# One input of VectorE's 500-column operations moved to PSUM in a four-layer graph network

### Which function is being tuned?

```python
# L0, GIN
agg = jax.ops.segment_sum(h[src], dst, num_segments=h.shape[0])
...
# L1, equivariant
ss, vs = s1[senders], v1[senders]
m_s_tp = jnp.einsum('emi,ei->em', vs, yv) * INV_SQRT3
...
S = jax.ops.segment_sum(m_s, receivers, num_segments=n) * inv
V = jax.ops.segment_sum(m_v.reshape(m_v.shape[0], -1), receivers, num_segments=n)...
...
# L2, attention
att = jnp.einsum('ehd,ehd->eh', q, k) / jnp.sqrt(jnp.float32(HEAD_DIM))
exp_att = jnp.exp(jnp.clip(att, -10.0, 10.0))
...
out = jax.ops.segment_sum(weighted_v, rows, num_segments=num_nodes)
...
# L3, GAT, three times
alpha = jax.nn.leaky_relu(al_s[s] + al_d[d] + al_e, 0.2)
amax = jax.ops.segment_max(alpha, d, num_segments=n)
ex = jnp.exp(alpha - amax[d])
denom = jax.ops.segment_sum(ex, d, num_segments=n)
out = jax.ops.segment_sum(h[s] * coef[:, None], d, num_segments=n)
```

### What was edited?

Long VectorE operations of the message stages get one of their two tensor inputs from PSUM. The ramp is copied to a PSUM bank at the start of each stage and read there. In GAT, `gat_source` is computed twice, to SBUF and to PSUM, and `mask` reads the one in PSUM; ScalarE writes its exponentials to PSUM, and `weigh` reads them there. In attention the products are written to PSUM, so the sums over them read PSUM; the exponentials are copied to PSUM by a new step, and the message product reads that copy. The skip products of the equivariant layer share the banks of `sums`.

```diff
@@ -490,10 +490,10 @@
 
-def one_hots(dve, m, onehot, place):
+def one_hots(dve, ramp, onehot, place):
 
     return dve.tensor_tensor(
-        onehot, m.ramp[:, 1:1 + LANES].unsqueeze(1).to_broadcast([SLOTS, GROUP, LANES]),
+        onehot, ramp[:, 0:LANES].unsqueeze(1).to_broadcast([SLOTS, GROUP, LANES]),
         place.to_broadcast([SLOTS, GROUP, LANES]), ALU.is_equal)
...
@@ -537,12 +537,12 @@
 
-def match_stage(dve, m, onehot, places, ready, used_by, ring=RING):
+def match_stage(dve, ramp, onehot, places, ready, used_by, ring=RING):
 
     def stage(k, s, used):
         dve.wait_ge(used_by, free(k, ring))
         dve.nop(nofuse=True)
-        one_hots(dve, m, onehot[:, s], places(k)).then_inc(ready, 1)
+        one_hots(dve, ramp, onehot[:, s], places(k)).then_inc(ready, 1)
     return stage
...
@@ -674,6 +676,8 @@
             dve.memset(m.acc[:, :, 0:D], 0.0).then_inc(cleared, 1)
+            dve.tensor_copy(ramp[:, 0:LANES], m.ramp[:, 1:1 + LANES]).then_inc(ramp_ready, 1)
+            dve.wait_ge(ramp_ready, 1)
             chain = Chain(dve, base_step)
...
@@ -683,7 +687,7 @@
                                                       added)
-            in_steps(dve, GROUPS, [(0, match_stage(dve, m, onehot, receiver_places(m), onehot_ready, summed)),
+            in_steps(dve, GROUPS, [(0, match_stage(dve, ramp, onehot, receiver_places(m), onehot_ready, summed)),
                                    (1, read_first), (1, read_second), (1, add)])
...
@@ -1056,7 +1060,6 @@
         species = ph.sbuf("species", [LANES, BLOCKS])
-        skip_bank = ph.psum("skip_bank", [LANES, 2, 512])
         gathered = software_dma_sems(nc, m, ph, DEEP)
...
@@ -1079,6 +1082,9 @@
         sums = ph.psum("sums", [128, 2, GROUP_PAIRS, 2 * D])
+        skip_bank = sums[0:LANES, :, :, :].rearrange("p s q f -> p s (q f)")
+        ramp = ph.psum("ramp", [128, 512])
+        ramp_ready = ph.sem("ramp_ready")
         block = ph.block()
...
@@ -1367,12 +1375,16 @@
         turned = ph.sbuf("turned", [LANES, RING, GROUP, SLOTS])
-        product = ph.sbuf("product", [SLOTS, 2, GROUP, D])
         score = ph.sbuf("score", [SLOTS, 2, GROUP, HEADS])
         message = ph.sbuf("message", [SLOTS, RING, GROUP, wide])
         turned_bank = ph.psum("turned_bank", [128, GROUP, SLOTS])
         query_bank = ph.psum("query_bank", [128, 2, GROUP, D])
         sums = ph.psum("sums", [128, 2, 512])
+        product = ph.psum("product", [128, 2, GROUP, D])
+        own = ph.psum("own", [128, 512])
+        raw = own[:, 128:128 + 2 * GROUP * HEADS].rearrange("p (s j h) -> p s j h", s=2, j=GROUP)
+        factors = own[:, 256:256 + RING * GROUP * HEADS].rearrange("p (s j h) -> p s j h", s=RING, j=GROUP)
+        ramp_ready, factors_ready = ph.sem("ramp_ready"), ph.sem("factors_ready")
         block = ph.block()
...
@@ -1439,8 +1451,10 @@
             dve.memset(m.acc[:, :, 0:wide], 0.0).then_inc(cleared, 1)
+            dve.tensor_copy(own[:, 0:LANES], m.ramp[:, 1:1 + LANES]).then_inc(ramp_ready, 1)
             dve.wait_ge(cleared, 1)
-            for s in (onehot_ready, product_ready, score_ready, clipped, messages_ready, first_added, added):
+            dve.wait_ge(ramp_ready, 1)
+            for s in (factors_ready, onehot_ready, product_ready, score_ready, clipped, messages_ready, first_added, added):
                 dve.sem_inc(s, CREDIT)
...
@@ -1455,32 +1469,37 @@
 
+                dve.tensor_reduce(raw[:, s % 2, :, :],
+                                  product[:, s % 2, :, :].rearrange("p j (h c) -> p j h c", h=HEADS), AX.X, ALU.add)\
+                    .then_inc(score_ready, 1)
+
+            def clip(k, s, used):
+
+                dve.wait_ge(score_ready, made(k))
+                dve.nop(nofuse=True)
                 dve.wait_ge(exp_ready, free(k, 2))
                 dve.nop(nofuse=True)
-                dve.tensor_reduce(score[:, s % 2, :, :],
-                                  product[:, s % 2, :, :].rearrange("p j (h c) -> p j h c", h=HEADS), AX.X, ALU.add)\
-                    .then_inc(score_ready, 1)
-
-            def clip(k, s, used):
-
-                dve.wait_ge(score_ready, made(k))
+                dve.tensor_scalar(score[:, s % 2, :, :], raw[:, s % 2, :, :], -10.0 * HEAD ** 0.5,
+                                  10.0 * HEAD ** 0.5, ALU.max, ALU.min).then_inc(clipped, 1)
+
+            def take_factors(k, s, used):
+                dve.wait_ge(exp_ready, made(k))
                 dve.nop(nofuse=True)
-                dve.tensor_scalar(score[:, s % 2, :, :], score[:, s % 2, :, :], -10.0 * HEAD ** 0.5,
-                                  10.0 * HEAD ** 0.5, ALU.max, ALU.min).then_inc(clipped, 1)
+                dve.tensor_copy(factors[:, s, :, :], message[:, s, :, D:wide]).then_inc(factors_ready, 1)
 
             def messages(k, s, used):
-                dve.wait_ge(exp_ready, made(k))
+                dve.wait_ge(factors_ready, made(k))
                 dve.nop(nofuse=True)
                 dve.tensor_tensor(message[:, s, :, 0:D].rearrange("p j (h c) -> p j h c", h=HEADS),
                                   rows[:, s, :, D:2 * D].rearrange("p j (h c) -> p j h c", h=HEADS),
-                                  message[:, s, :, D:wide].unsqueeze(3).to_broadcast([SLOTS, GROUP, HEADS, HEAD]),
+                                  factors[:, s, :, :].unsqueeze(3).to_broadcast([SLOTS, GROUP, HEADS, HEAD]),
                                   ALU.mult).then_inc(messages_ready, 1)
 
             read_first, read_second, add = add_stages(dve, m, m.sender_block, wide, sums_of_pair, summed, first_added,
                                                       added)
             in_steps(dve, GROUPS, [
-                (5, read_first), (3, multiply), (5, read_second), (4, messages), (3, scores), (5, add),
-                (1, match_stage(dve, m, onehot, sender_places(m), onehot_ready, summed)), (3, clip)])
+                (4, take_factors), (5, read_first), (3, multiply), (5, read_second), (4, messages), (3, scores), (5, add),
+                (1, match_stage(dve, own, onehot, sender_places(m), onehot_ready, summed)), (3, clip)])
 
...
@@ -1771,6 +1790,9 @@
         sums = ph.psum("sums", [128, 2, 512])
+        own = ph.psum("own", [128, 512])
+        source_again = own[:, 128:128 + RING * GROUP].rearrange("p (s j) -> p s j", s=RING)
+        weight_bank = ph.psum("weight_bank", [128, 512])
         block = ph.block()
...
@@ -1799,7 +1821,8 @@
                 act.wait_ge(shift_ready, made(k))
-                act.activation(weight[:, s % 2, :], weight[:, s % 2, :], ACT.Exp).then_inc(exp_ready, 1)
+                act.wait_ge(weighted_ready, free(k, 1))
+                act.activation(weight_bank[:, 0:GROUP], weight[:, s % 2, :], ACT.Exp).then_inc(exp_ready, 1)
 
...
@@ -1869,7 +1892,8 @@
             dve.memset(m.top[:, :], FAR).then_inc(cleared, 1)
-            dve.wait_ge(cleared, 4)
+            dve.tensor_copy(own[:, 0:LANES], m.ramp[:, 1:1 + LANES]).then_inc(cleared, 1)
+            dve.wait_ge(cleared, 5)
             for s in (other_ready, source_ready, masked_ready, found, with_al_d, found_alpha, top_ready, first_drop,
...
@@ -1882,22 +1906,23 @@
                 dve.tensor_tensor(
-                    other[:, s, :, :], m.ramp[:, 1:1 + LANES].unsqueeze(1).to_broadcast([SLOTS, GROUP, LANES]),
+                    other[:, s, :, :], own[:, 0:LANES].unsqueeze(1).to_broadcast([SLOTS, GROUP, LANES]),
                     m.record[:, ds(k * GROUP, GROUP), 1:2].to_broadcast([SLOTS, GROUP, LANES]), ALU.not_equal)\
                     .then_inc(other_ready, 1)
 
             def sources(k, s, used):
 
                 wait(gathered[s], used * (16 * GROUP) + 16 * GROUP)
-                dve.tensor_tensor(source[:, s % RING, :], rows[:, s, :, D + 1],
-                                  m.edge_logit[:, m.layer, ds(k * GROUP, GROUP)], ALU.add).then_inc(source_ready, 1)
+                logits = m.edge_logit[:, m.layer, ds(k * GROUP, GROUP)]
+                dve.tensor_tensor(source[:, s % RING, :], rows[:, s, :, D + 1], logits, ALU.add)
+                dve.tensor_tensor(source_again[:, s % RING, :], rows[:, s, :, D + 1], logits, ALU.add).then_inc(source_ready, 1)
 
             def mask(k, s, used):
 
                 wait(source_ready, made(k))
                 wait(masked_turned, free(k, 2))
                 dve.scalar_tensor_tensor(masked[:, s % 2, :, :], other[:, s, :, :], FAR,
-                                         source[:, s % RING, :].unsqueeze(2).to_broadcast([SLOTS, GROUP, LANES]),
+                                         source_again[:, s % RING, :].unsqueeze(2).to_broadcast([SLOTS, GROUP, LANES]),
                                          ALU.mult, ALU.add).then_inc(masked_ready, 1)
...
@@ -1952,7 +1977,7 @@
                 dve.scalar_tensor_tensor(weighted[:, s % 2, :, :], other[:, s, :, :], 0.0,
-                                         weight[:, s % 2, :].unsqueeze(2).to_broadcast([SLOTS, GROUP, LANES]),
```

(19 more changed lines are left out.)

### What does the profiler show before the change?

How to read it: one execution, slowest core, us unless ns; L and a number is a source line. 1 busy time by engine, 2 the same in 40 slices (tenths; PEclk the granted TensorE clock), 3 DMA queues, 4 the chain that set the end, 5 groups by cost and what they waited for, 6 DMA issues and landing times. The chain is left out here.

```text
span 8603.5 us, 148948 instructions
## 1 busy us (share of the span) xinstructions
PE 5772.3 (67%) x27495; PEld 4543.6 (53%) x27496; DVE 5470.9 (64%) x17354; ACT 1709.8 (20%) x7425; POOL 6003.7 (70%) x5788
## 2 busy tenths in 40 slices
PE   0499404444478888667677477788678778688886
PEld 0133103333334444445555367777577777588876
DVE  9999502222277777556666667776577776677776
ACT  0000000000111111112222123333233333233333
POOL 4888767777647777257777377777477777477774
PEclk9999755555578877578888667776677777666666
DMA  1000011112311111223333322222322223122223
GB/s 67 5 5 5 6 51 49 52 52 52 43 37 51 52 51 51 21 85 98 99 98 101 49 50 50 49 50 49 38 50 50 50 50 48 40 49 49 49 49 38
DMA packets 230761, 428.76 MB, mean 50 GB/s; under 512 B 99015, under 2 KB 136228, under 8 KB 229668
## 3 DMA queue, kind: packets, MB, share of 16 engines
q0 software_dynamic: 198080, 391.01, 19.9%
q1 hardware_dynamic: 32211, 31.52, 1.1%
q10 hardware_dynamic: 144, 3.41, 0.1%
HBM read 401.07 MB, written 24.49 MB: 49 GB/s over the span
## 5 line engine op out<-in xcount | busy, mean ns | idle before, releaser
L513 POOL DMA_INDIRECT gat_rows<-gat_table,gat_index x2496 | 2625.4, 1052 | 1074.1 <-issue 744.8
L513 POOL DMA_INDIRECT attention_rows<-attention_table,attention_index x832 | 844.6, 1015 | 450.7 <-issue 252.8
L351 POOL DMA_INDIRECT edges_by_receiver<-record,index x781 | 921.9, 1180 | 314.7 <-issue 237.8
L575 PE MATMUL gat_sums<-gat_rows,gat_weighted 128*125 128x129 f32 x4992 | 1070.0, 384 | 19.6 <-DVE gat_weighted L1954 11.6
L575 PE MATMUL gin_sums<-gin_rows,gin_onehot 128*125 128x128 f32 x1664 | 429.2, 439 | 949.9 <-DMA gin_rows<-in_x,gin_index 609.4
L513 POOL DMA_INDIRECT equivariant_rows<-equivariant_table,equivariant_index x832 | 814.8, 979 | 358.1 <-issue 242.5
L1837 PE MATMUL gat_turned_bank<-ident,gat_other 128*125 128x128 f32 x2496 | 598.3, 378 | 670.5 <-DVE gat_other L1884 666.6
L575 PEld LDWEIGHTS gat_sums<-gat_rows,gat_weighted 128*125 128x125 f32 x4992 | 982.0, 290 | 70.5 <-DVE gat_weighted L1954 68.6
L513 POOL DMA_INDIRECT gin_rows<-in_x,gin_index x832 | 787.3, 946 | 291.6 <-issue 238.9
L575 PEld LDWEIGHTS gin_sums<-gin_rows,gin_onehot 128*125 128x125 f32 x1664 | 368.0, 326 | 1011.2 <-DMA gin_rows<-in_x,gin_index 669.9
L1853 PEld LDWEIGHTS gat_terms_bank<-node_terms,gat_turned 125*128 125x128 f32 x4992 | 848.2, 255 | 0.0
(11 more groups left out here) (357 smaller groups left out, 10589.7 us busy)
## 6 DMA issues: line engine op xcount, KB each, us to landing
gat_rows<-gat_table,gat_index POOLq DMA_INDIRECT x2496, 2.6
gin_rows<-in_x,gin_index POOLq DMA_INDIRECT x832, 2.5
equivariant_rows<-equivariant_table,equivariant_index POOLq DMA_INDIRECT x832, 2.5
attention_rows<-attention_table,attention_index POOLq DMA_INDIRECT x832
edges_by_receiver<-record,index POOLq DMA_INDIRECT x782
records<-edges_by_receiver SPq DMA_DIRECT2D x1, 6656.0 KB, 18.4
gat_table<-h SPq DMA_DIRECT2D x6, 571.3 KB
edges_by_receiver<-records SPq DMA_DIRECT2D x1, 3328.0 KB, 21.2
```

The source lines that it names most:

```text
L351: pool.indirect_dma_start(out=table[:, :], out_offset=bass.IndirectOffsetOnAxis(ap=index[:, k % 2, c:c + 1], axis=0), in_=record[:, k % 2, ...
L513: pool.indirect_dma_start(out=rows[:, j, :], out_offset=None, in_=table, in_offset=bass.IndirectOffsetOnAxis(ap=index[:, j:j + 1], axis=0))\
L575: last = pe.matmul(sums_of_pair(s % 2, j // PAIR), left(j), right(j), start=j % PAIR == 0, stop=j % PAIR == PAIR - 1)
```

### How long did it take before?

| | |
|---|---|
| median of three runs | 8623.12 us (8607.89 to 8623.18) |
| profiled execution: time, span | 8604.8 us, 8603.5 us |
| granted TensorE clock, mean | 0.72 |
| GpSimd busy | 6003.7 us (70%) |
| TensorE matmuls busy | 5772.3 us (67%) |
| VectorE busy | 5470.9 us (64%) |
| ScalarE busy | 1709.8 us (20%) |
| DMA | 49 GB/s from and to HBM over the span |

### What was expected?

GpSimd's gathers in the message stages were taken as the bound. Gains of 265 us in GAT, 57 in attention and 10 in the equivariant layer make 332, less a tenth 300: 8623 - 300 = 8323 us, range 8265 to 8410.

### Faster or slower?

New time over old: 0.9612, so faster.

The kernel takes 8282.36 us (median of four runs, 8279.68 to 8298.03) against 8616.33 us before (four runs): a ratio of 0.9612, with a 95% interval of 0.9598 to 0.9626, or 334 us less. In 13 further runs of the kernel before, made beside the experiments, its median was 8602.63 us, by which the gain is 320 us; the two profiled executions differ by 325 us. The profiled execution after took 8279.68 us, its span is 8278.5 us.

What follows compares the result with a forecast made beforehand.

Steps and rivals of the forecast that it cites:

- What sets the pace: Message stages: GpSimd is the limit, four gathers per group, each about 0.95 us of work plus 0.30 us of issue time.
- What holds the gathers: GAT timeline: a gather starting inside a 500-column VectorE operation with two SBUF inputs stays until its end, 1.16 for 0.95 us.
- The sizes: Gather excess over 946 ns that goes: 265 us in GAT, 57 us in attention.
- The tenth taken off: Message stages: 332 us of gain cut to 300 us for small operations that keep two SBUF inputs.
- The low end of the range: Whole kernel: 8265 us, all of the gathers' excess gone.
- The equivariant layer: Its gathers' excess is 27 us; 10 us counted as gain, since its 384-column products stay in SBUF.
- The price: GAT: second `gat_source`, 163 ns per group, fits VectorE's 1.47 us idle, leaving about 0.9; attention's copy and chain also under slack.
- The way it could have ended slower: Any long VectorE operation holds GpSimd back, nothing gained, 102 us of added work on the path: 8725 us; slower 0.02.

### Why was the prediction right in its direction and size, and where a step missed?

The main cause: a VectorE operation with both tensor inputs in SBUF holds back an indirect gather that GpSimd starts meanwhile, and in the message stages GpSimd's issue of gathers is the path. Reading one input from PSUM took the mean GAT gather from 1,052 to 944 ns and the kernel from 8616.33 to 8282.36 us. With the second inputs of the two-input operations (the ramps, source logits, exponentials and attention factors) read from SBUF again, and all added work kept, the kernel took 8593.27 us and the gather 1,047 ns.

- **What sets the pace.** The prediction took GpSimd, at 0.95 us of work and 0.30 us of issue time per gather, as the limit, and reckoned all excess over it as time on the path. Right, before and after: one gather in 1.36 us became one in 1.24 us, which is 0.94 and 0.30, and GAT's stage lost 262.6 us of the 270 us that its gathers lost. It said that there is almost no other wait and named only the 744.8 us of issue time; GpSimd's idle time ahead of GAT's gathers has 329.3 us of waits for the index besides. In the message stages of the three layers those come to 3.0, 6.1 and 3.4 us, so nearly all of them lie between the stages, and the step holds.
- **What holds the gathers.** The prediction took a gather that starts while VectorE works on an operation with two SBUF inputs to be held until it is over, and read this from one gather. The cause is right. The experiments separate it from length alone: two extra 500-column comparisons per group in GIN (1.27 us the pair) cost 34 us more with both inputs in SBUF (8320.36 us) than with one in PSUM (8286.34 us), at a granted clock of 0.50 from 1265 to 2320 us in both. One thing is less than the prediction had it: not all of the operation's rest is lost, but 0.12 us less, in the mean of 183 gathers of the kernel before. The Trainium skill, "SBUF — State Buffer", section "Who interferes with whom", says that "a DVE instruction with two SBUF inputs contends with a GpSimd instruction that reads SBUF"; the gathers' index tile lies there, and the traces agree, with a gather of 1.17 us beside the comparisons with two SBUF inputs and one of 0.94 beside those with one. That it is the reading of the index that waits is not shown by a run. The same section infers that `tensor_tensor` does not stall the making of descriptors; GIN's gathers were held by it all the same, 990 against 944 ns in the mean of the two versions, and the measurement decides.
- **The sizes.** Attention was put at 57 us and its stage gave 56.0; GAT at 265 and gave 262.6.
- **The tenth taken off, a miss.** The prediction kept a tenth of the excess (about 32 us) for the small operations that still have two inputs in SBUF, such as sums of 4 columns. They cost nothing: the longest of 2,496 GAT gathers is 965 ns. A gather loses what is left of an operation less some 0.13 us, and the small ones last 0.15 to 0.22 us in all, so hardly anything is left to lose. Without the tenth the terms add up to 332 us, which looks like the 334 us measured, but that is in part luck: the four message stages together gave 317 us, 15 us lie in an unchanged stretch between the equivariant layer and attention whose length differs from kernel to kernel (183.4 to 198.5 us), and against the later runs of the kernel before the whole gain is 320 us. The low end of the range, 8265 us, was called all of the excess gone; by the prediction's own terms that is 8623 - 332 = 8291 us, and the kernel measured 8282.36.
- **The equivariant layer, a miss.** It was put at 10 us; its mean gather went from 979 to 983 ns and its stage grew by 3 us. Three more kernels with the same code in that stage have 974, 976 and 979 ns, so the change gave nothing that can be told from this spread. With the comparison reading SBUF again the mean was 990 ns, of which the gathers that start inside it (3 of 465 from 2600 to 3200 us) explain only some 2 ns; the rest stays open. The changed comparison is not what the gathers meet: from 2600 to 3200 us of the trace before, 2 of 470 gathers start inside it. In the trace after, they meet what was left alone: the gather at 3001.64 us (1.06 us) a 128-column sum and that at 3003.00 us (1.01 us) a 384-column product, both with two SBUF inputs:

```profile
3001.59 0.29 DVE L1221 TENSOR_TENSOR equivariant_dot<-equivariant_product 128x128 f32<-128x128 f32 x1
3001.64 1.06 POOL L513 DMA_INDIRECT equivariant_rows<-equivariant_table,equivariant_index  x1 [0.30 <-issue]
...
3002.65 0.55 DVE L1234 TENSOR_TENSOR equivariant_message<-equivariant_scalar_vt,equivariant_record 128x384 f32<-128x384 f32 x1
...
3003.00 1.01 POOL L513 DMA_INDIRECT equivariant_rows<-equivariant_table,equivariant_index  x1 [0.30 <-issue]
```

- **The price.** The prediction held that 163 ns more per group in GAT, a copy and a longer chain in attention stay in VectorE's slack, and that 0.9 us of it per group would be left. Right: VectorE's idle time ahead of `gat_source` is 604.2/624 = 0.97 us per group, and with all the added work kept and the reads back in SBUF the kernel took 8593.27 us against 8602.63 us of the kernel before.
- **The way it could have ended slower**, any long operation holding the gathers and 102 us of added work on the path, failed in both halves: beside the extra GIN comparisons with one input in PSUM the gathers stayed at 944 ns, and the added work without the relief left the kernel no slower than before.

### What carries over to other kernels?

Where GpSimd's indirect gathers set the pace, look at their shortest and longest durations, not at VectorE's load: the excess of the mean over the shortest (here 1,052 against 940 ns) was time lost beside VectorE, worth the count times the excess. See in the timeline which operations the long ones start inside. Take one input of the long two-input operations that gathers start inside to PSUM, be it a constant or a copy of 4 columns that is broadcast; the read cost nothing here (666 ns against 672). Which operations are worth it depends on where in the group the gathers start: one of GAT's three cost 110 us when put back, while the changed comparisons of GIN and of the equivariant layer gave nothing, as hardly a gather starts inside them (6 of 481 and 2 of 470 in 600 us of each stage before).

### What did the runs show of the hardware that was not expected?

- The hold is nearly one-sided. A long two-SBUF comparison that starts inside a gather is hardly delayed by it: `gat_other` took 672 ns in the mean with both inputs in SBUF and 666 with one, while gathers lasted up to 1,463 in place of 940 ns. The order at the start decides. Where gather and operation start together, the gather goes free and the operation takes 0.70 to 0.72 in place of 0.67 us: 11 gathers of the kernel before start within 0.01 us of an operation from 5200 to 5800 us, and all take 0.94 or 0.95 us. With one input in PSUM the operation takes 0.67 us there too. A gather that starts 0.03 us behind an operation with two SBUF inputs is held for nearly all of it. The Trainium skill, "SBUF — State Buffer", section "SBUF: two separate sides", says that whichever starts first has the shared ports for its whole instruction. For the gather as the later one the trace agrees, but for some 0.13 us of the operation that it doesn't lose. A gather that was first kept VectorE waiting for some 0.04 us, not for its 0.94.

```profile
5244.05 0.94 POOL L513 DMA_INDIRECT gat_rows<-gat_table,gat_index  x1 [0.30 <-issue]
5244.05 0.71 DVE L1954 SCALAR_TENSOR_TENSOR gat_weighted<-gat_other,gat_weight 128x500 f32<-128x500 f32 x1
...
5708.80 0.67 DVE L1884 TENSOR_TENSOR gat_other<-ramp,records 128x500 f32<-128x500 f32 x1
5708.83 1.45 POOL L513 DMA_INDIRECT gat_rows<-gat_table,gat_index  x1 [0.30 <-issue]
```

- Only operations with more than about 0.13 us left count, and it doesn't take 500 columns: a sum of 128 columns (0.29 us) held a gather for 0.12 us.
- TensorE's granted clock in an unchanged stretch (3530 to 3600 us) was 0.52 in the kernel before (0.50, the lower level of 1.2 GHz, from 3550 us on) and 0.81 after (1.00, the upper level of 2.4 GHz, from 3570 to 3590 us), after 80 us in which TensorE had been busy for 72.2 and 66.8 us. The same 128x160 matmuls took 512 and 347 ns, and the time between the stages' gathers there differed by 15 us. A difference of that size in a node stage says nothing of a change.
